# A graph network on one core: edge windows spread 15 and 35 over two stages instead of 25 and 25

**Trace summary.** One profiled execution on the slowest core, in us unless ns is written; L12 is line 12 of the kernel. 1 busy time (PEld: TensorE's weight loads), 2 busy tenths in 40 slices (PEclk: granted clock), 3 DMA queues, 4 the chain that ended last, 5 costly groups with the idle time before them and its releaser, 6 DMA issues. The chain is left out here.

```text
span 4642.2 us, 105288 instructions
## 1 busy us (share of the span) xinstructions
PE 2832.3 (61%) x35621; PEld 2399.8 (52%) x35621; DVE 2633.9 (57%) x5273; ACT 1446.1 (31%) x4165; POOL 2456.0 (53%) x2137
## 2 busy tenths in 40 slices
PE   0156447454564547777777777677646666666663
PEld 0134334333343346666666666566546666666663
DVE  2566547565565534434443444344377787777777
ACT  0244334343343311110111111011035555555552
POOL 0257767767666735555545545555524444444442
PEclk9985555555555568888888888888767787787786
DMA  6333334343232257777777777777455555555552
GB/s 207 73 126 127 128 126 153 117 151 126 102 132 75 84 218 273 283 252 256 275 257 266 266 251 277 257 249 280 149 189 187 190 198 198 186 186 190 191 197 90
DMA packets 247490, 874.91 MB, mean 188 GB/s; under 512 B 95287, under 2 KB 168620, under 8 KB 202240
## 3 DMA queue, kind: packets, MB, share of 16 engines
q1 hardware_dynamic: 183104, 736.18, 45.0%
q10 hardware_dynamic: 8928, 93.15, 5.0%
q0 software_dynamic: 55264, 42.62, 3.3%
HBM read 679.92 MB, written 201.77 MB: 190 GB/s over the span
## 5 line engine op out<-in xcount | busy, mean ns | idle before, releaser
L694 POOL DMA_INDIRECT slot_table<-w_pay,w_slot x1700 | 1869.6, 1100 | 1262.5 <-PEq L1086 588.2
L1088 PE MATMUL pL<-p_parts,p_adj 128*128 128x144 bf16 x12250 | 1016.1, 244 | 416.7 <-issue 350.7
L1088 PEld LDWEIGHTS pL<-p_parts,p_adj 128*128 128x128 bf16 x12250 | 907.4, 107 | 516.6 <-issue 512.6
L959 PE MATMUL pA<-ohk,ohb 128*128 128x98 bf16 x3200 | 355.7, 273 | 644.2 <-issue 316.2
L959 PEld LDWEIGHTS pA<-ohk,ohb 128*128 128x128 bf16 x3200 | 253.1, 130 | 766.9 <-issue 431.0
L1441 ACT ACTIVATE h_all<-c_rows,c_ac 128x48 f32<-128x48 f32 x2401 | 561.1, 323 | 69.9 <-DVE c_ac L1413 69.9
L1321 POOL TENSOR_TENSOR c_msg<-c_msg 128x637 f32<-128x637 f32 x196 | 232.9, 1188 | 625.2 <-DVE c_msg L1380 625.2
L983 ACT ACTIVATE adj<-pA 128x392 bf16<-128x392 f32 x800 | 367.2, 494 | 550.1 <-remote 293.7
L771 ACT ACTIVATE w_hid<-w_pH,b1c 96x512 f32<-96x512 f32 (+1 forms) x250 | 154.8, 619 | 1141.0 <-PE w_pH L729 655.7
L851 DVE COPY w_pay<-w_meta 128x24 f32<-128x24 f32 (+1 forms) x250 | 49.8, 199 | 730.9 <-remote 342.1
L1516 PE MATMUL cG<-tabp,c_ohT 128*128 128x81 bf16 x7056 | 373.3, 222 | 14.7 <-issue 12.0
(11 more groups left out here) (248 smaller groups left out, 3426.0 us busy)
## 6 DMA issues: line engine op xcount, KB each, us to landing
p_adj<-adj_table SPq DMA_DIRECT2D x250, 1568.0 KB
c_lanes<-lane_table SPq DMA_DIRECT2D x150, 768.0 KB, 6.7
adj_table<-adj ACTq DMA_DIRECT2D x50, 1568.0 KB
c_rows<-slot_table SPq DMA_DIRECT2D x255, 255.0 KB, 4.7
slot_table<-zero SPq DMA_DIRECT2D x42, 1249.5 KB
c_lanes<-lane_table SPq DMA_DIRECT2D x50, 832.0 KB
w_attr<-in_edge_attr_dram SPq DMA_DIRECT2D x50, 680.0 KB
slot_table<-w_pay,w_slot POOLq DMA_INDIRECT x1700
```

Of the source, the lines that this page charges most:

```text
L694: pool.indirect_dma_start(slotT, bass.IndirectOffsetOnAxis(ap=slot[:, t:t + 1], axis=0), pay[:, t, :], None, bounds_check=SLOTS - 1, oob_i ...
L959: m = nc.tensor.matmul(pA[:, n % 2, j * KG:(j + 1) * KG], ohb[:, b % OB, g * (PT // 2) + j, :], ohk[:, b % OB, g * (PT // 2) + j, :])
L1088: x_ = nc.tensor.matmul(pL[:, half, o * H3:(o + 1) * H3], adj[:, q, n * P:(n + 1) * P], parts[:, n, :, :].rearrange("p t f -> p (t f)"), s ...
```

**Old kernel.**

| what | value |
|---|---|
| time, median of 3 runs | 4619.5 us (4619.36 to 4634.87) |
| profiled execution, its time | 4643.75 us |
| its span | 4642.2 us |
| PE, PEld busy | 2832.3 us, 2399.8 us |
| DVE, ACT, POOL busy | 2633.9 us, 1446.1 us, 2456.0 us |
| DMA moved | 874.91 MB, 188 GB/s over the span |

**Reference program.**

```python
w = dinv[row] * dinv[col]                      # edges and self loops
def step(h, _):
    m = segment_sum(w[:, None] * h[row], col)
    return 0.2 * m + 0.8 * x, None
h, _ = scan(step, x, None, length=5)
x = layernorm(x + h)
gate = silu(edge_attr @ W1.T + b1) @ W2.T + b2
gate = gate + sum(emb[z[src]] * (emb[z[dst]] @ adaptW.T), -1, keepdims=True)
cw = where(dist < 6, 0.5 * (cos(pi * dist / 6) + 1), 0)
agg = segment_sum(gate * x[dst] * (cw * mult[dst])[:, None], src)
agg = agg / clip(segment_sum(mult[dst], src), 1e-8)[:, None]
out = layernorm(x + layernorm(x + agg) * gamma + beta)
```

**Patch.** The loops get 15 windows in the adjacency stage: ten beside four adjacency blocks each (a double turn) and five beside two; the scatters there are paced by a count of PE's batches. The propagation takes 35 windows, each beside one turn of seven block products, with seven block buffers instead of five and three accumulator groups instead of two; it covers 49 blocks per step instead of 50. The rows of keys are written from SBUF with a halo at the end of each partition, without the round trip through DRAM; the edge lists are loaded in the set-up, the node features in the index stage. Some start-up work of the windows and the read of the degrees move between stages, and one part of a table is copied at the start of the convolution.

```diff
...
+        MD = 7
+        NM = NB // MD
+        W0 = ND - STEPS * NM
+        DOUBLE = ND // 2 - W0
...
-        keyT = dram("key_table", [E + P], I32)
+        keyT = dram("key_table", [E], I32)
...
-                    node_in(sp, x_sb, x, s_load)
-                    with nc.allow_non_contiguous_dma(reason="one word per node"):
-                        node_in(sp, mult.rearrange("p (b o) -> p b o", o=1), node_vec.rearrange("(n o) -> n o", o=1), s_load)
-                        node_in(sp, z_sb.rearrange("p (b o) -> p b o", o=1), node_type.rearrange("(n o) -> n o", o=1), s_load)
+                    edges_in(sp)
+                    with nc.allow_non_contiguous_dma(reason="one word per row"):
...
                         sp.wait_ge(s_key, 1)
-                        sp.dma_start(keyT[0:E].rearrange("(p j) -> p j", p=SP_), key_sb[:, :]).then_inc(s_keyT, 16)
+                        whole = key_sb[:, 0:P]
+                        rows = bass.AP(whole.tensor, whole.offset, [list(whole.ap[0]), [AL, NR], [1, P]])
+                        sp.dma_start(edgeT.rearrange("(p n) k -> p n k", p=SP_), rows).then_inc(s_edge, 16)
+                        sp.dma_start(keyT.rearrange("(p j) -> p j", p=SP_), key_sb[:, 0:ST]).then_inc(s_keyT, 16)
...
-                        sp.wait_ge(s_keyT, 32)
-                        sp.dma_start(edgeT, bass.AP(keyT.tensor, 0, [[AL, NA], [1, P]])).then_inc(s_edge, 16)
...
+                            if q == 2:
+                                node_in(sp, x_sb, x, s_node)
+                                with nc.allow_non_contiguous_dma(reason="one word per node"):
+                                    node_in(sp, mult.rearrange("p (b o) -> p b o", o=1), node_vec.rearrange("(n o) -> n o", o=1), s_node)
+                                    node_in(sp, z_sb.rearrange("p (b o) -> p b o", o=1), node_type.rearrange("(n o) -> n o", o=1), s_node)
+                                sp.dma_start(gb[:, 0, :], gamma.rearrange("(o n) -> o n", o=1).to_broadcast([P, H])).then_inc(s_node, 16)
+                                sp.dma_start(gb[:, 1, :], beta.rearrange("(o n) -> o n", o=1).to_broadcast([P, H])).then_inc(s_node, 16)
...
+                        win.pool_start(pool)
...
-                        sp.sem_inc(s_zd, 16)
-                        FILLS = (ND + 2 - DG) // 2
-                        with sp.Fori(0, FILLS) as it:
-                            at_w = win.load_keys(sp, it)
-                            win.load_attr(sp, it, at_w)
-                            sp.wait_ge(s_zd, it * 32 + 16)
+                        with sp.Fori(0, DOUBLE) as w:
+                            at_w = win.load_keys(sp, w)
+                            win.load_attr(sp, w, at_w)
+                            sp.wait_ge(s_zd, w * 64 + 16 * DG)
                             sp.sem_inc(s_clear, 1)
-                            for n in range(2):
-                                sp.dma_start(stretch(2 * it + DG + n), zero[:, :].unsqueeze(1)).then_inc(s_zd, 16)
-                        sp.wait_ge(s_zd, FILLS * 32 + 16)
-                        with sp.Fori(FILLS, ND // 2) as it:
-                            at_w = win.load_keys(sp, it)
-                            win.load_attr(sp, it, at_w)
+                            for n in range(4):
+                                sp.dma_start(stretch(4 * w + DG + n), zero[:, :].unsqueeze(1)).then_inc(s_zd, 16)
+                        for n in range(4 * DOUBLE + DG, ND + 2):
+                            sp.dma_start(stretch(n), zero[:, :].unsqueeze(1)).then_inc(s_zd, 16)
+                        sp.wait_ge(s_zd, 16 * (ND + 2))
+                        sp.wait_ge(s_degT, 16)
+                        with nc.allow_non_contiguous_dma(reason="a word per node"):
+                            sp.dma_start(deg[:, :], degT.rearrange("(b p) -> p b", p=P)).then_inc(s_degT, 16)
+                        with sp.Fori(DOUBLE, W0) as w:
+                            at_w = win.load_keys(sp, w)
+                            win.load_attr(sp, w, at_w)
                             sp.sem_inc(s_clear, 1)
+                        sp.wait_ge(s_degT, 32)
...
+                        with pool.Fori(0, DOUBLE) as w:
+                            pool.wait_ge(s_clear, w + 1)
+                            def in_step(t):
+                                pool.wait_ge(s_turn, w * (2 * MARKS) + (14 + t * (2 * MARKS) // WT))
+                                pool.sem_inc(s_poolgo, 1)
+                            win.scatter(pool, w, in_step)
+                        with pool.Fori(DOUBLE, W0) as w:
+                            pool.wait_ge(s_clear, w + 1)
+                            def in_single(t):
+                                pool.wait_ge(s_turn, w * MARKS + (DOUBLE * MARKS + 6 + t * MARKS // WT))
+                                pool.sem_inc(s_poolgo, 1)
+                            win.scatter(pool, w, in_single)
...
-                        with dve.Fori(0, ND // 2) as it:
-                            for u in range(2):
-                                D = 2 * it + u
-                                for b in range(NBAT):
-                                    at = bass.ds(D * GB + b * PT, PT)
-                                    dve.wait_ge(s_grp, D * (2 * NBAT) + 2 * b + 2)
-                                    nc.vector.tensor_tensor(ohb[:, b % OB, :, :].rearrange("p q (a t) -> p q a t", t=2), twos(P),
-                                                            pair_b[:, at, :].unsqueeze(2).to_broadcast([P, PT, P // 2, 2]), ALU.is_equal)
-                                    last = nc.vector.tensor_tensor(ohk[:, b % OB, :, :].rearrange("p q (a t) -> p q a t", t=2), twos(KG),
-                                                                   pair_k[:, at, :].unsqueeze(2).to_broadcast([P, PT, KG // 2, 2]), ALU.is_equal)
-                                    last.then_inc(s_oh, 1)
-                                    turn = u * NBAT + b
-                                    if turn == 0:
-                                        win.fields(dve, it)
-                                    if turn == 1:
-                                        win.counts(dve, it)
-                                    if 5 <= turn < 8:
-                                        win.ranks(dve, it, turn - 4)
-                                    if turn >= 7 and turn % 2:
-                                        win.rows_out(dve, it, (turn - 7) // 2)
+                        def one_hots(D, b):
+                            at = bass.ds(D * GB + b * PT, PT)
+                            dve.wait_ge(s_grp, D * (2 * NBAT) + 2 * b + 2)
+                            nc.vector.tensor_tensor(ohb[:, b % OB, :, :].rearrange("p q (a t) -> p q a t", t=2), twos(P),
+                                                    pair_b[:, at, :].unsqueeze(2).to_broadcast([P, PT, P // 2, 2]), ALU.is_equal)
+                            last = nc.vector.tensor_tensor(ohk[:, b % OB, :, :].rearrange("p q (a t) -> p q a t", t=2), twos(KG),
+                                                           pair_k[:, at, :].unsqueeze(2).to_broadcast([P, PT, KG // 2, 2]), ALU.is_equal)
+                            last.then_inc(s_oh, 1)
+                        with dve.Fori(0, DOUBLE) as w:
+                            for turn in range(2 * MARKS):
+                                one_hots(4 * w + turn // NBAT, turn % NBAT)
+                                if turn == 0:
+                                    win.fields(dve, w)
+                                if turn == 2:
+                                    win.counts(dve, w)
+                                if turn in (6, 8, 10):
+                                    win.ranks(dve, w, turn // 2 - 2)
+                                if turn >= 12 and turn % 4 == 0:
+                                    win.rows_out(dve, w, turn // 4 - 3)
+                        with dve.Fori(DOUBLE, W0) as w:
+                            for turn in range(MARKS):
+                                one_hots(2 * w + 2 * DOUBLE + turn // NBAT, turn % NBAT)
+                                if turn == 0:
+                                    win.fields(dve, w)
+                                if turn == 1:
+                                    win.counts(dve, w)
+                                if 5 <= turn < 8:
+                                    win.ranks(dve, w, turn - 4)
+                                if turn >= 7 and turn % 2:
+                                    win.rows_out(dve, w, (turn - 7) // 2)
...
+                        def batch(D, b):
+                            pe.wait_ge(s_oh, D * NBAT + b + 1)
+                            pe.sem_inc(s_turn, 1)
+                            for g in range(2):
+                                n = 2 * b + g
+                                pe.wait_ge(s_ev, D * (2 * NBAT) + n + 1)
+                                for j in range(PT // 2):
```

(119 more changed lines are left out.)

184 lines of the change are left out of this document (76 added, 108 removed).

**Predicted.** Scatters were to bound the adjacency stage before the change, and PE, POOL's scatters and transfers, close together, the propagation after it. Terms -490 + 170 - 50, about -370, less 20 for collisions, gave 4270 us, range 4170 to 4400.

**After the run.** The edit saved 3.1% of the run time.

The kernel after takes 4497.0 us (median of 10 runs, 4485.3 to 4505.4) against 4646.7 us for the kernel before (10 runs, 4613.4 to 4700.3): a ratio of 0.969, 95% interval 0.965 to 0.973. It is faster by 3.1%, or some 145 us; the forecast was about 350 us. The ratio is taken over the executions in the faster of two states alone, while the two medians, 150 us apart, are over all ten.

The account below looks back on a forecast made before the run.

Parts of the forecast that it names:

- Adjacency: Adjacency stage: scatters set the pace, some 56 us per window; 15 windows take about 910 us against 1400, 490 saved.
- Propagation: Propagation stage: 35 windows at 52 us make 1820 us, plus 30, against 1680; 170 us given back.
- the step that failed: Propagation: ten blocks less three leave products, window's work and gaps at about 50 us of 66; 52 us taken.
- the steps' ends: Propagation: 30 us added to the 1820 us of the 35 windows.
- The case against: Propagation turn stays at 66 us, gaps going with the window, 2310 us; double turns save only 400: 4790 us; slower 0.06.
- The three limits: Propagation, per window: products, work and gaps about 50 us, POOL's 34 scatters 46 us, transfers at 264 GB/s 47 us.
- Start: Index stage and start-up: no round trip for the key rows saves some 40 to 50 us, moved start-up work about 10.
- The table copy: Copy of one part of a table at the convolution's start: costs 5 us.
- the 20 us for collisions: Whole kernel: zero fills, scatters and block writes colliding take 20 us off the gain of about 370.

**Why the prediction was wrong.**

The forecast was 4270 us (4170 to 4400), a gain of 350; the kernel took 4497, a gain of about 145. The direction and the largest term were right; the price of the propagation was mis-sized, and two smaller terms failed, the start and the end.

The main cause of the missing gain: the scatters, the indirect DMAs of 128 rows that POOL issues, hold the matmuls up. A turn of the propagation is the block products beside one set of edges, and a set has 34 scatters. Moving ten sets into the propagation put these 34, nearly back to back, beside seven block products instead of ten, and they make a turn 23 us longer. With the scatters of the propagation left out, the turn of the changed kernel fell from 57.8 to 34.7 us and the kernel from 4497 to 3665 us; in the kernel before, the turn fell from 66.4 to 41.6 us. With every row dropped instead of written the turn stayed at 57.4 us, and with half of the adjacency bytes loaded at 57.0 us, so it is neither the writes nor the loads. With half of the scatters, spread along the products, the turn was 37.3 us; with the same half put together, mostly in runs of 8 and 9 without a pause, it was 46.2 us. With plain DMAs of the same rows in place of the scatters it was 40.7 us, and no product inside a block started more than 0.45 us after the one before it, which in the changed kernel happens 16.5 times in a turn. What costs is therefore indirect DMAs beside the products, and most of all when they follow one another without a pause.

Point by point:

- Adjacency: that the scatters set the pace before, at some 56 us per set, and that four blocks beside a set would fill their time was right. The forecast was 60 to 63 us for a double turn (four blocks), 57 for a single one (two) and 490 us saved. The double turns took 62 us and the single ones 52, and the stage went from 1425 to 884 us: 541 saved.
- Propagation: the step that failed scaled a turn's products, own work and gaps down from 66 to about 50 us when three of ten blocks go, and took 52. It counted the scatters as a limit beside PE, POOL's 46 us of issue, and put what they cost PE itself at nothing. The gaps do not go with the blocks: PE was idle for 16.1 us in a turn of ten blocks and for 15.6 in one of seven, where 11 had to be left by that scaling. And the products themselves took more of PE's time, 90.3 ns instead of 82.9, as the granted clock fell from 0.84 to 0.80 in the middle of the stage; for 343 products that is 2.5 us. A turn took 57.8 us. With the steps' ends, for which 30 us had been added, the stage was to take 1850 us and took 2021; it grew by 360 us and not by 170. The case against, as the prediction named it, was this one, that the gaps stay with the set; but it left the turn at 66 us, as if the time of three blocks' products stayed too.
- The three limits that the prediction set side by side were POOL's 46 us of issue, the transfers at 47 us and PE at 50. Only in the run without scatters could two of the real ones be seen: PE and the loads together need about 35 us, and the transfers run at 344 GB/s where 264 had been taken for their rate (at 401 GB/s in the kernel before without its scatters). That 264 GB/s was the pace of a PE that was held up. POOL's 46 us stand: a turn that keeps all 34 scatters would not come down to 35 us even if they held no product up.
- Start: 40 to 50 us were to come from writing the key rows directly, and some 10 from moved start-up work. The rows' gathers did start 29 us earlier, at 99 us, but DVE took up their result at 140.4 instead of 141.2 us. From 60 to 119 us it stood idle ahead of the step that reads the node types; the queue that loads them was at the issue of the key table from 38 to 95 us, and issued the types only then. The 21 us that followed were 8.6 us more of waiting for types and work, of which about 5 us were the windows' start-up that the change had moved there. A wait was taken away that another one covered. The stage to the first one-hot product became 3 us shorter.
- End: the forecast had nothing for it. The scatters of the last set are paced along 28 marks and run on after the last product: the last one ends 35 us behind it (3204.6 against 3169.3), before it was 13 us. The stretch up to the convolution grew by 28 us. The table copy, for which 5 us were reckoned, takes 4.3 us beside DVE's own work and does not show.

The sum: -541 + 360 - 3 + 12 + 28 + 2 = -142 us, which is the difference of the two spans. Against the forecast's -490 + 170 - 50 + 20 = -350 the adjacency stage gained 51 us more, the propagation gave back 190 more, the start brought 47 less, the end and the joints between the stages cost 42 that had no term, and the 20 us for collisions cannot be told apart from these. The gain in the adjacency stage that nobody had forecast hid a part of the miss; that was luck.

The clock is part of the price. Of the 23.1 us per turn, 12.8 are idle time, and 10.3 are the same matmuls taking longer: 343 products at 90.3 instead of 67.5 ns are 7.8 us of that. In three slices of 4 us in the middle of the propagation the granted clock goes from 1.00 to 0.92 to 0.50 (2.4 to 1.2 GHz) while the matmuls that start thin out from 49 to 16 to 6; the level falls after they have thinned out. The Trainium skill, "TensorE: Matmul & The Clock Gate", section "What's actually happening", has the array at 2.4 GHz when it has been busy and at 1.2 GHz after idleness; this trace agrees.

The Trainium skill, "SBUF — State Buffer", section "Who interferes with whom", says, of the engines' ports to SBUF, that PE and ACT never wait on anyone. Taken as a rule for all that runs beside a matmul, it would have the scatters cost the matmuls nothing beyond what the program waits for. Here single matmuls came 0.71 us apart inside a block, with no wait in the program, and only in kernels with scatters beside them; so it cannot be taken that far. The measurement does not show at what place the two meet, and so says nothing against the rule for the ports.

What stays open: what in the indirect form does it, the reading of the row numbers or the longer work on each DMA (1.06 us of POOL against 0.54 for a plain one), and where PE meets it. That POOL issues DMAs is not enough: the plain ones follow one another every 0.60 us, most of them in runs of 8 or 16, and keep POOL busy for 18.2 us of a turn, about as long as half of the scatters do, and put no step of more than 0.45 us between two products inside a block. The 40.7 us of that turn have another limit, the transfers, with the DMA engines 99% busy.

**What to carry to other kernels.**

Idle time that the profile puts down to no releaser has to be assigned before it is scaled: take the same stretch in one more arrangement, or look at whether the gaps come with the bytes, with the products or with another engine's instructions. When a stream of indirect DMAs runs beside matmuls, look at how closely they follow one another and spread them along the work (here 17 in a turn cost 2.6 us spread out and 11.5 put together), and count the matmuls in slices of a few microseconds beside them. A rate seen in a stretch is not a limit until the stretch has been seen without its other load.

**What the runs showed of the hardware that was not expected.**

Beside a run of indirect DMAs on POOL, about 1.3 us from one to the next, PE's matmuls are slow for 9 to 13% of the time at the first two and for 62 to 90% from the fifth to the fourteenth, in the changed kernel; in one stretch of it single matmuls stand 0.71 us apart. It happens while the DMA engines are 14% busy and also when every row is dropped. With plain DMAs of the same rows on POOL, 0.60 us from one to the next, no product inside a block starts more than 0.45 us after the one before it. Without any of these DMAs the same 343 products and the set's own work take 34.7 us at a granted clock of 0.97, with the indirect ones 57.8 us at 0.80.
